# Attention and mixture of experts on one core: the chain of batch 2 at wider steps, weight chunks split in turn through six places, padding rows copied inside DRAM

**Profiler page.** The page is one execution under the profiler, slowest core; times in us unless marked ns, Lnnn a source line. Parts: engine busy times, 40 slices in busy tenths (PEclk is TensorE's granted clock), DMA queues, the critical chain, the costliest instruction groups (busy, mean ns, idle before and its releaser), DMA issues.

```text
span 452.0 us, 9847 instructions
## 1 busy us (share of the span) xinstructions
PE 368.5 (82%) x3273; PEld 200.4 (44%) x3277; DVE 296.5 (66%) x694; ACT 189.4 (42%) x322; POOL 134.9 (30%) x106
## 2 busy tenths in 40 slices
PE   2488697899866899789688850899999999999980
PEld 1133354457533475446353440345555554455540
DVE  5377789966889669965887899354445554555540
ACT  2000353454542545356777543144444444444430
POOL 1061043000308202240204526014443433434443
PEclk9855599999998999989889955799999999999997
DMA  5994289939516947220126935268988878778664
GB/s 164 243 274 128 63 276 419 240 111 353 196 36 195 282 101 224 83 75 1 48 69 195 393 135 189 49 118 149 157 116 153 138 129 143 130 135 139 118 105 46
DMA packets 103258, 71.41 MB, mean 158 GB/s; under 512 B 72159, under 2 KB 94495, under 8 KB 103199
## 3 DMA queue, kind: packets, MB, share of 16 engines
q1 hardware_dynamic: 88230, 57.90, 47.8%
q0 software_dynamic: 7728, 11.44, 13.5%
q10 hardware_dynamic: 7260, 1.55, 2.1%
HBM read 30.26 MB, written 13.42 MB: 97 GB/s over the span
## 4 chain that ended last, share of the span: by engine, by line
PE 52%; DVE 29%; DMA 8%; issue 4%; POOL 3%; SPq 2%; ACT 1%; POOLq 0%; ACTq 0%; DVEq 0%
PE PT L1332 12%; PE PS L1332 11%; DVE MX L929 6%; PE PY L1343 4%; PE PS L1211 4%; PE PM L1343 3%; DVE MXW L993 3%; PE PK L1246 2%; PE PY L1267 2%; PE PK L1251 2%; PE PS L1204 2%; PE PY L1345 2%; SPq L477 2%; PE PM L1345 2%; DVE PART L923 2%
## 5 line engine op out<-in xcount | busy, mean ns | idle before, releaser
L758 ACT ACTIVATE PR<-PK 128x384 f32<-128x384 f32 (+1 forms) x128 | 66.2, 544 | 74.5 <-PE PK L1251 74.0
L707 POOL DMA_INDIRECT out<-PR,XG x39 | 61.0, 1564 | 104.7 <-DMA out<-PR,XG 64.4
L929 DVE TENSOR_REDUCE MX<-PS 128x3 f32<-128x480 f32 (+1 forms) x96 | 55.6, 598 | 21.5 <-PE PS L1211 20.4
L1246 PE MATMUL PK<-CB 128*128 128x384 bf16 (+1 forms) x128 | 49.0, 383 | 4.8 <-DMA QS<-MT 2.8
L693 POOL DMA_INDIRECT xs<-XR,POS x32 | 35.4, 1105 | 46.6 <-DVE XR L1093 34.3
L1251 PE MATMUL PK<-QS,KS 99*128 99x192 bf16 (+1 forms) x256 | 48.9, 274 | 0.0
L811 ACT ACTIVATE VA<-VA 128x512 f16<-128x512 f32 x39 | 24.6, 630 | 56.8 <-DVE VA L1118 56.8
L1121 DVE TENSOR_TENSOR VA<-VA 128x512 f16<-128x512 f32 x39 | 27.0, 692 | 27.2 <-ACT VA L811 27.2
L1204 PE MATMUL PS<-CB 128*128 128x96 bf16 (+3 forms) x192 | 27.6, 230 | 16.1 <-DVE MX L929 12.5
L1267 PE MATMUL PY<-PR,VA 128*32 128x192 f32 (+1 forms) x512 | 39.8, 378 | 0.7 <-ACT PR L758 0.7
L1211 PE MATMUL PS<-KS,QS 96*32 96x160 bf16 (+2 forms) x1024 | 40.1, 257 | 0.0
(11 more groups left out here) (203 smaller groups left out, 635.5 us busy)
## 6 DMA issues: line engine op xcount, KB each, us to landing
W1S<-w SPq DMA_DIRECT2D x27, 512.0 KB, 6.1
QS<-PART SPq DMA_DIRECT2D x42, 128.0 KB, 3.2
KS<-PART SPq DMA_DIRECT2D x36, 128.0 KB, 3.4
C<-w SPq DMA_DIRECT2D x8, 512.0 KB, 5.3
VA<-w SPq DMA_DIRECT2D x5, 512.0 KB, 9.5
X<-x SPq DMA_DIRECT2D x4, 512.0 KB, 8.0
W1S<-ctx_t SPq DMA_DIRECT2D x4, 512.0 KB, 6.1
C<-ctx_in SPq DMA_DIRECT2D x4, 512.0 KB, 7.6
```

What stands on the lines that cost most here:

```text
L707: pool.indirect_dma_start(out[:, :], bass.IndirectOffsetOnAxis(XG[:, j, 0:1].bitcast(U32), 0), YO[:, j % 4, :], None, compute_op=ALU.add). ...
L758: nc.scalar.activation(PR[:, n % P_BUFS, 2 * pair:2 * pair + 2, 0:w], PK[pair][:, 0:2 * w].rearrange("p (h q) -> p h q", h=2), ACT.Exp).th ...
L929: nc.vector.tensor_reduce(MX[:, b % 2, t, heads.start:heads.stop:DB], max_bank(i)[0][:, 0:nh * BAND].rearrange("p (h c) -> p h c", h=nh), ...
L1246: nc.tensor.matmul(bank_, ident_b, CB[:, C_MT + c0:C_MT + c0 + w].unsqueeze(1).to_broadcast([P, 2, w]), start=True, stop=False, skip_group ...
```

**Starting point.**

| what | value |
|---|---|
| median of 3 runs | 455.22 us (455.22 to 457.69) |
| the profiled execution's own time, and its span | 454.33 us, 452.0 us |
| busy share over the span: PE, DVE, ACT, POOL | 82%, 66%, 42%, 30% |
| steps of the last batch | about 202 to 245 us |
| its tail: last projection, gate, routing, scatter | about 245 to 283 us |
| first expert product | 287.44 us |
| TensorE's granted clock in 202 to 216, 216 to 231, 231 to 245 us | 1.00, 0.77, 1.00 |

**Computes.**

```python
# B=4 batches, T=512 tokens, D=256, 16 heads of 16, window 64; 8 experts, FI=512, top 2
x = x + tanh(g_xattn) * attention(layernorm(x), ctx, ctx, W_proj, b_proj)   # |query - key| <= 64
xn = layernorm(x)
scores = xn @ Wg.T                       # [b, t, 8]
top, idx = top_k(scores, 2);  probs = softmax(top)
h = silu(xn @ W1[e].T) * (xn @ W2[e].T)  # for each expert e
x = x + tanh(g_ffn) * sum_over_top2(probs * (h @ W3[e].T))
```

**Patch.** The scatter chain of batch 2 is laid to later steps of batch 3: gturn 0 from step 7 to 8, the rank, gates and scatter from step 12 to 13. The chunks are split in the order w1, other, w1, other, so that a w1 chunk no longer follows the one before it directly. Places for loaded chunks: XN, three of PART and the two of C, six in turn, all filled in batch 2; a place is loaded again once its low half is made. One more chunk is split within the steps (14, not 13). The wait for batch 2's scatters moves from the XN2 writes of VectorE to the XR writes of ScalarE. The padding rows are copied from DRAM to DRAM rather than from SBUF. TensorE's first three tiles wait for 20 chunks rather than 24.

```diff
-STAGES = (0, 1, 2, 0, 1, 2, 0, 1, 3, 4, 5, 6, 2, 0, 1, 3)
-SPLIT_ORDER = ([(0, e) for e in range(E)] + [(w, e) for w in (1, 2) for e in range(E // 2)] +
-               [(w, e) for w in (1, 2) for e in range(E // 2, E)])
+SPLIT_ORDER = [chunk for i in range(E) for chunk in ((0, i), (1 + i // (E // 2), i % (E // 2)))]
+SPLIT_ORDER += [(w, e) for w in (1, 2) for e in range(E // 2, E)]
+STAGED = [i for i, (w, _) in enumerate(SPLIT_ORDER) if w]
+PLACES = 6
 def stage_of(i):
+    n = STAGED.index(i)
+    return n % PLACES, n // PLACES + 1, STAGED[n - PLACES] if n >= PLACES else None
...
-                if 2 <= v < 4 * NG - 1:
+                if v >= 2:
                     steps.append(("whigh", splits))
                     splits += 1
+            if b == B - 2 and v == 8:
+                steps.append(("wstage",))
...
-    last = ["high", ("yturn", b, NG - 1), "high", ("ynorm", b, NG - 1), ("pturn", b, 0), ("pturn", b, 1), "high", "low", "low",
-            ("proj", b, 0), "high", "low", ("proj", b, 1), ("ln2", b), "high", "low", ("xn2", b), "high", "low", ("gturn", b, 0),
-            ("gturn", b, 1), "high", ("gate", b, 0), ("gate", b, 1), ("top2", b, 0), ("gates", b, 0), ("rank", b, 0),
+    last = ["high", "low", ("yturn", b, NG - 1), "high", ("ynorm", b, NG - 1), "high", ("pturn", b, 0), ("pturn", b, 1),
+            "low", "low", ("proj", b, 0), "high", "low", ("proj", b, 1), ("ln2", b), "high", "low", ("xn2", b), "high", "low",
+            ("gturn", b, 0), ("gturn", b, 1), "high", "high", ("gate", b, 0), ("gate", b, 1), ("top2", b, 0), ("gates", b, 0),
...
     if b == B - 2:
-        steps = [[], [("yturn", b, NG - 1), ("ynorm", b, NG - 1)], [("pturn", b, 0)], [("proj", b, 0), ("pturn", b, 1)],
-                 [("proj", b, 1)], [("ln2", b)], [("xn2", b)], [("gturn", b, 0)], [("gate", b, 0)], [("gturn", b, 1)],
-                 [("gate", b, 1)], [("top2", b, 0)], [("rank", b, 0), ("gates", b, 0), ("send", b, 0)]]
+        at = {1: [("yturn", b, NG - 1), ("ynorm", b, NG - 1)], 2: [("pturn", b, 0)], 3: [("proj", b, 0), ("pturn", b, 1)],
+              4: [("proj", b, 1)], 5: [("ln2", b)], 6: [("xn2", b)], 8: [("gturn", b, 0)], 9: [("gate", b, 0), ("gturn", b, 1)],
+              10: [("gate", b, 1)], 11: [("top2", b, 0)], 13: [("rank", b, 0), ("gates", b, 0), ("send", b, 0)]}
+        steps = [at.get(v, []) for v in range(4 * NG)]
...
-                queue.dma_start(xs[bass.ds(row, P), :], PAD[:, e, :]).then_inc(spare_out, 16)
+                queue.dma_start(xs[bass.ds(row, P), :], pad[e]).then_inc(spare_out, 16)
...
+                elif step[0] == "whigh" and SPLIT_ORDER[step[1]][0] > 0:
+                    n = STAGED.index(step[1]) + PLACES
+                    if n < len(STAGED):
+                        sp.wait_ge(w_low, step[1] + 1)
+                        stage(STAGED[n])
...
                     if w == 0:
-                        if i >= 1:
-                            act.wait_ge(w_low, i)
+                        if e >= 1:
+                            act.wait_ge(w_low, SPLIT_ORDER.index((0, e - 1)) + 1)
...
-            pe.wait_ge(w_low, NCHUNKS)
+            pe.wait_ge(w_low, SPLIT_ORDER.index((2, E // 2)))
```

More of the change, by code:

```diff
@@ L60 @@
 NCHUNKS = 3 * E
-STAGES = (0, 1, 2, 0, 1, 2, 0, 1, 3, 4, 5, 6, 2, 0, 1, 3)
-def stage_of(i):
[L67 to L72, removed]
-SPLIT_ORDER = ([(0, e) for e in range(E)] + [(w, e) for w in (1, 2) for e in range(E // 2)] +
-               [(w, e) for w in (1, 2) for e in range(E // 2, E)])
+X_SCALE = 2.0 ** 11
+SPLIT_ORDER = [chunk for i in range(E) for chunk in ((0, i), (1 + i // (E // 2), i % (E // 2)))]
+SPLIT_ORDER += [(w, e) for w in (1, 2) for e in range(E // 2, E)]
+STAGED = [i for i, (w, _) in enumerate(SPLIT_ORDER) if w]
+PLACES = 6
+def stage_of(i):
+    n = STAGED.index(i)
+    return n % PLACES, n // PLACES + 1, STAGED[n - PLACES] if n >= PLACES else None
 C_ID, C_MS, C_MT = 0, P, P + 3 * BAND
@@ L235, in schedule @@
     b = B - 1
-    highs, lows = iter(range(splits, NCHUNKS)), iter(range(splits, NCHUNKS))
-    last = ["high", ("yturn", b, NG - 1), "high", ("ynorm", b, NG - 1), ("pturn", b, 0), ("pturn", b, 1), "high", "low", "low",
-            ("proj", b, 0), "high", "low", ("proj", b, 1), ("ln2", b), "high", "low", ("xn2", b), "high", "low", ("gturn", b, 0),
-            ("gturn", b, 1), "high", ("gate", b, 0), ("gate", b, 1), ("top2", b, 0), ("gates", b, 0), ("rank", b, 0),
-            "high", "low", ("scores2", b), ("top2", b, 1), ("gates", b, 1), ("rank", b, 1), ("send", b, 0),
+    highs, lows = iter(range(splits, NCHUNKS)), iter(range(splits - 1, NCHUNKS))
+    last = ["high", "low", ("yturn", b, NG - 1), "high", ("ynorm", b, NG - 1), "high", ("pturn", b, 0), ("pturn", b, 1),
+            "low", "low", ("proj", b, 0), "high", "low", ("proj", b, 1), ("ln2", b), "high", "low", ("xn2", b), "high", "low",
+            ("gturn", b, 0), ("gturn", b, 1), "high", "high", ("gate", b, 0), ("gate", b, 1), ("top2", b, 0), ("gates", b, 0),
+            ("rank", b, 0), "high", "low", ("scores2", b), ("top2", b, 1), ("gates", b, 1), ("rank", b, 1), ("send", b, 0),
             ("send", b, 1), ("table",)]
@@ L340, in build @@
         TILF, ONE8 = sb("TILF", [P, E]), sb("ONE8", [P, E])
-        late = XN[0:1, :, :, :, :].rearrange("p t b c h -> p (t b c h)")
+        late = VA[0:1, 0, :, :, :].rearrange("p t h c -> p (t h c)")
         PAST, BEF = (late[:, NTILES * E * i:NTILES * E * (i + 1)].rearrange("p (j e) -> p j e", e=E) for i in range(2))
@@ L353, in build @@
         arena = VA[:, :, :, :, :].rearrange("p a t h c -> p (a t h c)")
-        STAGE = [C[:, 0, :, :].rearrange("p t d -> p (t d)"), C[:, 1, :, :].rearrange("p t d -> p (t d)"),
-                 W1S[:, E, :]] + [arena[:, CHUNK * i:CHUNK * (i + 1)] for i in range(4)]
+        parts = PART[:, :, :, :, :].rearrange("p s n b t -> p (s n b t)").bitcast(F32)
+        STAGE = [XN[:, :, :, :, :].rearrange("p t b c h -> p (t b c h)")] + [
+            parts[:, CHUNK * i:CHUNK * (i + 1)] for i in range(3)] + [
+            C[:, i, :, :].rearrange("p t d -> p (t d)") for i in range(2)]
         SIL = arena[:, 0:2 * FI].rearrange("p (n i) -> p n i", n=2)
@@ L365, in build @@
               for half in (W1S[:, E, :], arena2[:, 8 * D:12 * D]) for i in range(2)]
-        PAD = PART[:, :, :, :, :].rearrange("p s n b t -> p (s n b t)").bitcast(F32)[:, 0:E * ROW].rearrange(
-            "p (e r) -> p e r", e=E)
         PT = [bank("PT0"), bank("PT1")]
@@ L406, in build @@
         ctx_in_ready = [sem(f"ctx_in{b}") for b in range(B)]
-        small_in, pad_in, spare_out = (sem(n) for n in (
-            "small_in", "pad_in", "spare_out"))
+        small_in, spare_out = sem("small_in"), sem("spare_out")
         ones_in, w_in, cb_in = sem("ones_in"), sem("w_in"), sem("cb_in")
@@ L431, in build @@
         w_raw_in = [sem(f"w_raw_in{e}") for e in range(E)]
-        stage_in = [sem(f"stage_in{i}") for i in range(max(STAGES) + 1)]
+        stage_in = [sem(f"stage_in{i}") for i in range(PLACES)]
         w_scanned, w_power, em_ready, scales_ready, w_high, w_low = (sem(n) for n in (
@@ L487, in pad_rows @@
         def pad_rows(queue, experts):
-            queue.wait_ge(pad_in, 16)
             queue.wait_ge(ends_ready, 1)
@@ L507, in load_turned, with stage @@
                 sp.dma_start(CT[:, :, :], ctx_t[:, :, b * T:(b + 1) * T]).then_inc(ct_in[b], 16)
+            def stage(i):
+                w, e = SPLIT_ORDER[i]
+                sp.dma_start(STAGE[stage_of(i)[0]], (w1, w2, w3)[w][:, e].rearrange(
+                    "p b i -> p (b i)")).then_inc(stage_in[stage_of(i)[0]], 16)
             load_x(0)
@@ L518, in _ @@
                         "p b i -> p (b i)")).then_inc(w_raw_in[i % E], 16)
-                elif step[0] == "wturn":
+                elif step[0] == "wstage":
+                    sp.wait_ge(q_turned, 4 * B)
+                    stage(STAGED[0])
                     for side in range(2):
@@ L522, in _ @@
                             stacks_landed(sp, B - 1, side, half)
[L523 to L539, removed]
+                    for i in STAGED[1:4]:
+                        stage(i)
+                    sp.wait_ge(v_ready, B)
+                    sp.wait_ge(ts_ready, freed["gturn", B - 3, 1])
+                    sp.wait_ge(pm_free, freed["gate", B - 3, 1])
+                    for i in STAGED[4:PLACES]:
+                        stage(i)
+                elif step[0] == "whigh" and SPLIT_ORDER[step[1]][0] > 0:
[3 more added lines that the diff above has]
+                        stage(STAGED[n])
                 if step[0] == "split" and step[2] == 0 and step[1] + 1 < B:
@@ L770, in _ @@
                     b, k = step[1:]
+                    if b >= 1:
+                        act.wait_ge(sent, 16 * TOPK * TPB * b)
                     act.wait_ge(xn2_ready, 4 * (b + 1))
@@ L777, in _ @@
                         act.wait_ge(scales_ready, 1)
-                    if i == E:
```

(4 more changed lines are left out.)

**After the run.** Run time went down by 0.51%.

The kernel after takes 453.85 us (median of 20 runs) and the kernel before, run beside it, 455.95 us. The ratio is 0.9949 with a 95% interval of 0.9927 to 0.997, which is some 2.3 us of the 455.95 (1.4 to 3.3 us). It compares the fast runs alone and so differs a little from that of the medians. The forecast was 5 us.

The account below looks back on a forecast made before the run. Up to the last scatter no engine is full: TensorE is held by VectorE's output in the last batch's steps, and the experts wait for all rows. 455.2 - 4 (steps) - 1 (tail) = 450.2 us, range 446.5 to 454.2.

Parts of the forecast that it names:

- the right sign: Whole kernel: faster, 450.2 us from 455.2; chances 0.55 faster by over 1%, 0.38 within 1%, 0.07 slower by over 1%.
- the waits counted as gain: Last batch's steps: later gturn and rank remove most of TensorE's 2.99 and 1.98 us waits; 4 us of gain counted.
- The bound taken from a mean: Last batch's steps: VectorE busy 33.45 and ScalarE 32.35 of 43 us, so the steps can hardly fall under 38 us.
- one more low half in the steps: Last batch's steps: VectorE and ScalarE each get one more chunk, of 1.27 or 1.15 us.
- The slow clock: Last batch's steps: some 1.5 us of slow TensorE clock should go along with the first wait, for XN2.
- The term for the loads: Tail: the 5.48 us load into C that holds ScalarE, then VectorE's projection, goes; 1 us of gain counted.
- The way to the other side: Last batch and tail: later scatters hold GpSimd and XR, VectorE's backlog moves, DRAM copies land late; no gain, 457 us.
- The copies inside DRAM: Tail, in the case against the gain: padding copies land after the last scatter, costing 1 to 2 us.
- The sum given for this side: Whole kernel: 1 to 2 us for each of three adverse effects and no gain kept give 457 us.

**Why the prediction was wrong.**

The forecast had the right sign, and the time of 453.85 us lies within its 446.5 to 454.2 us; but that range reached down to a gain of 1 us, so that this says little. The change gained some 2.3 us where 5 were forecast. In the traces the steps of the last batch are 1.0 us shorter, where 4 were counted, and the last batch's first scatter leaves 0.6 us sooner behind them, where 1 was counted.

**What carried the measured gain.** The new order of the splits, the six places, the moved wait for the scatters and the paddings, put in without the wider placing, took the kernel to 0.9965 of before (0.9938 to 0.9993). The whole change took it to 0.9949 (0.9927 to 0.997). The main cause of the measured 0.5% is therefore the part of the change that moves splits and loads, with 0.35%. The wider placing put in alone gave 1.0021 (0.9988 to 1.0055), but with two costs that the whole change does not have: VectorE waited 1.68 us for a half whose chunk was late, and 2.33 us for batch 2's scatters to land. Beside the other edits the placing is worth 0.16%, which is within the noise.

The traces show the way for part of the gain only. ScalarE's 5.5 us of waits for chunks (200 to 262 us) are gone, the 0.48 us that VectorE then waited for ScalarE's half are gone, and the first scatter leaves 0.6 to 0.7 us sooner after the steps. The time from the last scatter's issue to the first expert product was 7.7 to 10.5 us in eight of the nine profiled executions (the ninth was held by zeros that its edit writes). It was 8.58 us in before, 7.83 in after and 9.37 in the kernel that is after with the old placing, whose code there is the same; the 0.75 us between before and after are thus no gain that can be read off. The paddings inside DRAM and the earlier release of the first tiles were not tried by themselves. In the traces of before and after the fetch of the first rows began 0.73 us behind the last scatter's landing, so the paddings did not hold it, and in before the last low half was made 2.7 us ahead of the first product, which waited for its rows.

**The step that failed: the waits counted as gain.** The prediction said that later transposes and rank products take away TensorE's waits of 2.99 and 1.98 us, and with them 1.5 us of slow clock, and kept 4 us of the sum. The waits fell, to 2.01 and 0.90 us, but one of 2.06 us for exps and smaller ones came up beside them, and the steps shortened by 0.97 us. XN2, the normalized rows of batch 2 that TensorE turns, was ready 20.6 us after the start of the last batch's steps in both traces, because the chain that makes it was not moved: TensorE did one step's scores ahead of the wait instead of behind it. By the fourth of the five output copies that mark these steps the kernel after was 2.8 us ahead, and in the last stretch, where the rank products and the slow clock now lie, it lost 1.8 us of them.

**The bound taken from a mean.** The prediction saw VectorE busy 33.45 us of 43 and took it that the steps could fall to 38 us. That share is a mean. Ahead of the new wait VectorE is busy 10.72 of 11 us (225 to 236 us of after), and the exps stood behind one that waited for its result. The prediction also gave VectorE one more low half in the steps. It makes 13 there before and after; only ScalarE gets one more. The 38 us could nearly be had, but not by this change: with nine low halves of 1.28 us all but left out (and left at zero) and with throw-away matmuls in TensorE's waits the steps took 38.57 us and the whole kernel 0.982 of before.

**The slow clock, a second holder of the same microseconds.** The prediction tied the slow stretch to the XN2 wait and let it go with it. The traces tie it less firmly. A wait of 2.01 us for XN2 left the clock at 2.4 GHz in the trace of after, and was followed by 10.2 us at 1.2 GHz in that of the relieved kernel after (the one without most of the nine low halves), whose work up to there is the same. Taking VectorE's low halves away alone left the steps at 42.39 us, as TensorE at half clock was full then (9.62 of 10 us); holding the clock up alone left them at 41.55 us, as VectorE was full then (9.86 of 10 us); both together gave 38.57 us. These are single executions. In the medians the two are worth 0.54% and 0.36% alone (0.9949 less 0.9895, 0.9949 less 0.9913) and 1.29% together (0.9949 less 0.982); each ratio is known to 0.2 to 0.6%, so the gain of both is clear of noise, and that it is more than the sum of the two is not. The Trainium skill, "TensorE: Matmul & The Clock Gate", section "What's actually happening", says that the array's clock is released by recent activity and that the place where it changes varies from run to run; these traces agree in that: ahead of the last batch, where the two kernels do the same products, one profiled execution has 10.3 us of half clock (60 to 200 us) and the other 20.4 us.

**The term for the loads had about the right size.** The prediction gave 1 us for the load waits of the tail. Measured to the first scatter it is 0.6 us after the whole change and 0.7 us after the part without the wider placing. The load waits can bear on the steps too, which the prediction did not see: in the kernel before with TensorE's waits filled, the high half ahead of the last exps waited 1.21 us for its chunk, TensorE 2.04 us for those exps, and the steps took 44.03 us.

**The way to the other side.** Batch 2's scatters, sent later, were to hold GpSimd and the XR buffer from the last layer norm. In the whole change they came close: GpSimd was done 0.70 us before it was needed, where it had 3.95 us in before, and this cost nothing. The buffer held nothing either, as the wait for it had been moved; with the placing put in alone, where the wait stays on VectorE, it came true, with the 2.33 us named above. The copies inside DRAM did not end last. The sum given for this side does not come out: three effects of 1 to 2 us each on 455.2 us are 458.2 to 461.2 us, not 457.

**What to carry to other kernels.**

A wait that two engines can fill is not a gain until both are looked at in the very window of the wait: read each engine's busy share there, not over the stage, and ask what TensorE's clock did. Moving a consumer later does not shorten a wait whose producer's chain stays where it is. Work that queues in order behind one late chunk takes exps and products with it, so look at loads that only just arrive as well. When a half of a change is put in alone, look in its trace for waits that the other half had removed, before its ratio is called its worth.

**What the runs showed of the hardware.**

- With the same work up to there and the same wait of 2.01 us, TensorE's clock stayed at 2.4 GHz in one execution (after) and fell to 1.2 GHz for 10.2 us in another (after with VectorE relieved). Single profiles of the same products differ in half-clock time ahead of the last batch by 10 us (60 to 200 us: 10.3 us in before, 20.4 us in after). In these two that batch started 2.00 us apart, nearly as much as the whole gain.
- One scatter of batch 2 took 7.27 us from issue to landing while weight chunks were being loaded (the wider placing alone; 410 GB/s from 257 to 265 us); the last scatter of the tail took 3.91 to 5.59 us over eight executions. The transposes that fetch the first rows brought TensorE to its first product 2.85, 3.54 and 4.72 us after their start, and the first and the last of these are of kernels with the same instructions at this place (after, and after with the old placing).
- Eight value products took 0.53 us at full clock and 0.87 us at half clock, 1.6 times, not twice.
- A high half that waited 1.21 us for its chunk held exps whose scores were ready (the kernel before with its waits filled). The Trainium skill, "TensorE: Matmul & The Clock Gate", section "Architectural detail: the array is 16× 32×32, not 1× 128×128", calls the queues of ScalarE and VectorE strictly first in, first out; the trace agrees.
